# An attention kernel: 512 KB transfers cut into 256 KB halves issued at points of the step, and V's low half subtracted on VectorE from the bank

### Which function is being tuned?

```python
...
qh = proj(q, Wq, bq)     # q, k and v are all ctx
kh = proj(k, Wk, bk)
vh = proj(v, Wv, bv)
scores = jnp.einsum('bnqhd,bnkhd->bnhqk', qh, kh) * scale
scores = scores + jnp.where(km[:, :, None, None, :] > 0, 0.0, NEG)
attn = jax.nn.softmax(scores, axis=-1)
out = jnp.einsum('bnhqk,bnkhd->bnqhd', attn, vh).reshape(N, T, C)
out = out @ W_out.T + b_out
out = out.transpose(0, 2, 1) * masks
...
out = _chunk_attn(ctx, ctx, ctx, masks, W_in, b_in, W_out, b_out) + x
mu = jnp.mean(out, axis=2, keepdims=True)
var = jnp.mean(jnp.square(out - mu), axis=2, keepdims=True)
return (out - mu) * jax.lax.rsqrt(var + EPS)
```

### What was edited?

There are two parts. The context loads, the x loads and the stores of 512 KB are each issued as two halves of 256 KB, and SyncE waits in each step for marks of PE's progress (the scores, the Q or K projection, the V or output projection) before it issues the next of them; the x loads come two steps later, and the mask load (256 KB) stays whole. And ACT makes only the high half of V; DVE, in the even steps and behind the low half of the probabilities, subtracts it from the bank, so that the float32 tile and POOL's subtraction go, and the bank is free when DVE is done.

```diff
                     v, j = (i + 5) // 4, (i + 5) % 4
                     return (k_lo_done, v * G + j + 1) if j < G else (q_lo_done, v * G + j - 1)
                 if late and i % 2 == 1 and -3 <= i <= 2 * UNITS * 2 - 5:
-                    return v_hi_done, (i + 3) // 2 + 1
+                    return v_lo_done, (i + 3) // 2 + 1
                 if late and i % 2 == 0 and i >= 10:
                     return y_masked, (i - 10) // 2 + 1
                 turn -= 3
...
             return at.item(-2, 4, UB, UNITS)
 
         def x_load_of(at):
-            return at.item(7, 4, UB, UNITS)
+            return at.item(9, 4, UB, UNITS)
 
         def rstd_of(at):
             return at.item(28, SB, 1, N)
...
                 t0 = v % UB * UNIT
                 return slice(t0, t0 + UNIT)
 
-            def load_context(at):
+            def load_context(at, g):
                 v = ctx_load_of(at)
-                sp.dma_start(ctx_raw[v % 2][:, :, :], ctx_v[at.b + v // UB, :, :, tokens(v)]) \
+                sp.dma_start(ctx_raw[v % 2][:, g, :], ctx_v[at.b + v // UB, :, g, tokens(v)]) \
                   .then_inc(ctx_loaded[v % 2], 16)
 
             for k, m in enumerate(W_ORDER):
...
                     src = w_in.rearrange("(m t p) c -> m p t c", p=P, t=G)[m, :, :, :]
                 sp.dma_start(w_rows[:, m * G:(m + 1) * G, :], src).then_inc(w_loaded[k], 16)
                 if k == 0:
-                    load_context(At(0, FIRST))
+                    for g in range(G):
+                        load_context(At(0, FIRST), g)
             sp.dma_start(b_in_col[:, :], b_in.rearrange("(t p) -> p t", p=P)).then_inc(b_loaded, 16)
             sp.dma_start(b_out_col[:, :], b_out.rearrange("(t p) -> p t", p=P)).then_inc(b_loaded, 16)
-            registers = [sp.alloc_register(f"wait{k}") for k in range(5)]
 
             def step(at):
-                waits = []
-                v_ctx, v_mask, v_x = ctx_load_of(at), mask_load_of(at), x_load_of(at)
+                v_ctx, v_mask, v_x, bv = ctx_load_of(at), mask_load_of(at), x_load_of(at), out_of(at, 1)
+                if v_ctx is not None and first_unit(at, v_ctx):
+                    v_ctx = None
+                r, j = scores_of(at), qk_of(at)
+                w, y = v_of(at), y_of(at)
+
+                def store(g):
+                    n, v = bv
+                    wait(sp, at, out_done, UB * G, n * UB * G + v * G + g + 1)
+                    sp.dma_start(out_v[at.b + n, :, :, tokens(v)].rearrange("g p t -> p g t")[:, g, :],
+                                 out_tiles[v][:, g, :]).then_inc(stored[v], 16)
+
+                if r is not None:
+
+                    wait(sp, at, scored, SB, r + 1)
                 if v_ctx is not None:
 
-                    waits.append((ctx_lo_done, UB * G, (v_ctx - 1) * G, 1))
-                if v_mask is not None:
-
-                    waits.append((y_masked, UB * G, (v_mask - MASKS + 1) * G, 1))
-                if v_x is not None:
-
-                    waits.append((z_done, UB * G, (v_x - 1) * G, 1))
-                wait_all(sp, at, waits, registers)
-                if v_ctx is not None and not first_unit(at, v_ctx):
-                    load_context(at)
+                    wait(sp, at, ctx_lo_done, UB * G, (v_ctx - 1) * G)
+                    load_context(at, 0)
                 if v_mask is not None:
                     v = v_mask
                     row = masks[at.b + v // UB, :, tokens(v)]
+
+                    wait(sp, at, y_masked, UB * G, (v - MASKS + 1) * G)
                     sp.dma_start(mask[v % MASKS][:, :], row.to_broadcast([P, UNIT])) \
                       .then_inc(mask_loaded[v % MASKS], 16)
                 if v_x is not None:
                     v = v_x
-                    sp.dma_start(x_sb[v % 2][:, :, :], x_v[at.b + v // UB, :, :, tokens(v)]) \
+
+                    wait(sp, at, z_done, UB * G, (v - 1) * G)
+                    sp.dma_start(x_sb[v % 2][:, 0, :], x_v[at.b + v // UB, :, 0, tokens(v)]) \
                       .then_inc(x_loaded[v % 2], 16)
-                bv = out_of(at, 1)
+                if j is not None:
+
+                    wait(sp, at, qk_proj, SB, j + 1)
+                if v_ctx is not None:
+                    load_context(at, 1)
+                if v_x is not None:
+                    v = v_x
+                    sp.dma_start(x_sb[v % 2][:, 1, :], x_v[at.b + v // UB, :, 1, tokens(v)]) \
+                      .then_inc(x_loaded[v % 2], 16)
                 if bv is not None:
-                    n, v = bv
-
-                    wait(sp, at, out_done, UB * G, n * UB * G + (v + 1) * G)
-                    sp.dma_start(out_v[at.b + n, :, :, tokens(v)].rearrange("g p t -> p g t"), out_tiles[v]) \
-                      .then_inc(stored[v], 16)
+                    store(0)
+                if w is not None:
+
+                    wait(sp, at, v_proj, SB // 2, w + 1)
+                elif y is not None:
+                    wait(sp, at, y_proj, UB * G, y + 1)
+                if bv is not None:
+                    store(1)
 
             all_steps(sp, step)
 
             for s in stored:
-                sp.wait_ge(s, 16 * N + 16)
+                sp.wait_ge(s, 32 * N + 32)
 
         @block.gpsimd
         def _(pool):
...
 
                     wait(pool, at, y_masked, UB * G, y + 1)
                     if g == 0:
-                        wait(pool, at, x_loaded[v % 2], UB // 2, v // 2 + 1, 16)
+                        wait(pool, at, x_loaded[v % 2], UB // 2, v // 2 + 1, 32)
                     wait(pool, at, out_done, UB * G, y - 2 * UB * G + 1)
                     pool.tensor_tensor(z_sb[v // UB % 2][:, v % UB, g, :], y_sb[:, :], x_sb[v % 2][:, g, :], ALU.add) \
                         .then_inc(z_done, 1)
 
-                w = v_of(at, 1)
-                if w is not None:
-                    wait(pool, at, v_hi_done, SB // 2, w + 1)
-                    pool.tensor_tensor(v_part(w, LO), v_whole[:, :, :], v_part(w, HI), ALU.subtract).then_inc(v_lo_done, 1)
                 n = rstd_of(at)
                 if n is not None:
 
...
         @block.scalar
         def _(act):
             for s in stored:
-                act.sem_inc(s, 16)
+                act.sem_inc(s, 32)
 
             def split_context(at):
                 v = ctx_split_of(at)
 
-                wait(act, at, ctx_loaded[v % 2], UB // 2, v // 2 + 1, 16)
+                wait(act, at, ctx_loaded[v % 2], UB // 2, v // 2 + 1, 32)
                 wait(act, at, v_proj, SB // 2, 2 * (v - 1))
                 nc.scalar.activation(ctx_hi[v % 2][:, :, :], ctx_raw[v % 2][:, :, :], ACT.Copy) \
                     .then_inc(ctx_hi_done, 1)
...
                     wait(act, at, v_proj, SB // 2, w + 1)
 
                     wait(act, at, attended, SB, 2 * (w - VS) + 2)
-                    nc.scalar.activation(v_part(w, HI), v_tiles(w), ACT.Copy)
-                    wait(act, at, v_lo_done, SB // 2, w)
-                    nc.scalar.activation(v_whole[:, :, :], v_tiles(w), ACT.Copy).then_inc(v_hi_done, 1)
+                    nc.scalar.activation(v_part(w, HI), v_tiles(w), ACT.Copy).then_inc(v_hi_done, 1)
                 r = scores_of(at, 3)
                 if r is not None:
 
...
                         dve.wait_ge(y_bias_ready, 1)
                     dve.scalar_tensor_tensor(out=y_sb[:, :], in0=y_bank_of(y), scalar=y_bias[:, g:g + 1],
                                              in1=mask[v % MASKS][:, :], op0=ALU.add, op1=ALU.mult).then_inc(y_masked, 1)
+                w = v_of(at, 1)
+                if w is not None:
+                    wait(dve, at, v_hi_done, SB // 2, w + 1)
+                    dve.tensor_tensor(v_part(w, LO), v_tiles(w), v_part(w, HI), ALU.subtract).then_inc(v_lo_done, 1)
                 y = y_of(at, 3)
                 if y is not None:
                     v, g = y // G, y % G
```

More of the change, by code:

```diff
@@ L156, in build @@
         v_sb = [sb(f"v_sb{i}", [P, 2, 2, C], F16) for i in range(VS)]
-        v_whole = sb("v_whole", [P, 2, C], F32)
         row_max = [sb(f"row_max{i}", [P, 8], F32) for i in range(2)]
@@ L526, in step @@
                     wait(act, at, rstd_done, 3, 3 * n + 3)
-                    wait(act, at, stored[v], 1, n + 1, 16)
+                    wait(act, at, stored[v], 1, n + 1, 32)
                     for g in range(G):
```

### What does the profiler show before the change?

How to read it: one execution, slowest core, us unless ns; L and a number is a source line. 1 busy time by engine, 2 the same in 40 slices (tenths; PEclk the granted TensorE clock), 3 DMA queues, 4 the chain that set the end, 5 groups by cost and what they waited for, 6 DMA issues and landing times.

```text
span 1189.9 us, 68067 instructions
## 1 busy us (share of the span) xinstructions
PE 1116.5 (94%) x30488; PEld 741.1 (62%) x30488; DVE 1028.4 (86%) x1906; ACT 852.8 (72%) x1482; POOL 887.2 (75%) x840
## 2 busy tenths in 40 slices
PE   7999999999999989999999899999999989899983
PEld 4666666666666666666666566666666656566651
DVE  4989989998998989889889898888988879888993
ACT  5766776777778677776777767767776767767764
POOL 3777877877787777767778777777768767787773
PEclk9999999999999999999999999999999999999997
DMA  4222142324315324242233223233242332423213
GB/s 125 82 84 92 63 148 91 115 96 128 119 56 162 87 88 127 68 142 92 83 127 109 101 92 125 86 127 105 70 145 82 110 105 70 147 85 105 92 57 143
DMA packets 63875, 122.87 MB, mean 103 GB/s; under 512 B 5216, under 2 KB 6240, under 8 KB 63584
## 3 DMA queue, kind: packets, MB, share of 16 engines
q1 hardware_dynamic: 63584, 118.51, 30.6%
HBM read 84.94 MB, written 33.55 MB: 100 GB/s over the span
## 4 chain that ended last, share of the span: by engine, by line
PE 92%; issue 4%; DVE 1%; ACT 1%; POOL 1%; DMA 0%; ACTq 0%; SPq 0%; DVEq 0%; POOLq 0%
PE ring_bank L671 41%; PE ring_bank L789 14%; PE t_bank L744 13%; PE o_bank L730 10%; PE s_bank L707 8%; PE s_bank L698 5%; DMA w_rows<-in_L_xattn_W_in_dram 0%; POOL z_sb L401 0%; DVE probs L586 0%; ACT w_t L529 0%; DVE row_max L573 0%; DVE y_sb L610 0%; DVE row_sum L579 0%; ACT w_rows L529 0%; DVE q_sb L566 0%
## 5 line engine op out<-in xcount | busy, mean ns | idle before, releaser
L441 POOL TENSOR_TENSOR probs<-probs,row_inv 128x512 f32<-128x512 f32 x256 | 273.6, 1069 | 112.1 <-DVE row_inv L593 111.8
L486 ACT ACTIVATE pt_hi<-t_bank 128x512 f16<-128x512 f32 x256 | 154.0, 601 | 240.9 <-PE t_bank L744 240.8
L573 DVE TENSOR_REDUCE row_max<-s_bank 128x8 f32<-128x512 f32 x256 | 176.0, 687 | 62.3 <-PE s_bank L707 61.5
L407 POOL TENSOR_TENSOR v_sb<-v_whole,v_sb 128x512 f16<-128x512 f32 x128 | 148.2, 1158 | 94.3 <-ACT v_whole L480 94.3
L598 DVE TENSOR_TENSOR pt_lo<-t_bank,pt_hi 128x512 f16<-128x512 f32 x256 | 167.2, 653 | 37.2 <-ACT pt_hi L486 36.9
L433 POOL TENSOR_TENSOR ctx_lo<-ctx_raw,ctx_hi 128x512 f16<-128x512 f32 x127 | 145.4, 1166 | 61.5 <-ACT ctx_hi L454 61.5
L401 POOL TENSOR_TENSOR z_sb<-y_sb,x_sb 128x512 f32<-128x512 f32 x128 | 162.8, 1272 | 19.9 <-DVE y_sb L610 19.9
L586 DVE TENSOR_TENSOR probs<-s_bank,row_max 128x512 f32<-128x512 f32 x256 | 174.4, 681 | 0.0
L579 DVE TENSOR_REDUCE row_sum<-probs 128x8 f32<-128x512 f32 x256 | 173.1, 676 | 0.0
L744 PE MATMUL t_bank<-ident,probs 128*128 128x128 f32 x1024 | 168.8, 288 | 4.1 <-issue 3.8
L518 ACT ACTIVATE probs<-probs 128x512 f32<-128x512 f32 x256 | 162.7, 636 | 2.7 <-DVE probs L586 2.7
(11 more groups left out here) (62 smaller groups left out, 2185.7 us busy)
## 6 DMA issues: line engine op xcount, KB each, us to landing
ctx_raw<-in_ctx_dram SPq DMA_DIRECT2D x64, 512.0 KB, 4.9
x_sb<-in_x_dram SPq DMA_DIRECT2D x64, 512.0 KB, 5.7
mask<-in_mask_Bx1x_ff_dram SPq DMA_DIRECT2D x64, 256.0 KB, 5.7
out_dram<-w_rows SPq DMA_DIRECT2D x32, 512.0 KB, 3.1
out_dram<-w_t SPq DMA_DIRECT2D x32, 512.0 KB, 3.2
w_rows<-in_L_xattn_W_in_dram SPq DMA_DIRECT2D x3, 256.0 KB, 5.5
w_rows<-in_L_xattn_W_out_dram SPq DMA_DIRECT2D x1, 256.0 KB, 6.2
b_in_col<-in_L_xattn_b_in_dram SPq DMA_DIRECT2D x1, 3.0 KB, 5.1
```

Source lines behind the costliest of these rows:

```text
L441: pool.tensor_tensor(p3, p3, inv, ALU.mult).then_inc(normed, 1)
L573: dve.tensor_reduce(by_row(row_max[r % 2]), s_rows(), AX.X, ALU.max).then_inc(max_done, 1)
```

### How long did it take before?

| | before |
|---|---|
| median of three runs | 1190.73 us (1181.45 to 1190.78) |
| profiled execution: its own time | 1191.74 us |
| profiled execution: its span | 1189.9 us |
| PE busy | 1116.5 us, 94% |
| DVE busy | 1028.4 us, 86% |
| ACT busy | 852.8 us, 72% |
| POOL busy | 887.2 us, 75% |
| chain of work that ended last | PE 92%, issue 4%, all else 4% |
| DMA, hardware queue of the kernel | 118.51 MB, 30.6% of 16 engines |
| DMA, instruction queues | 4.36 MB, 1.4% of 16 engines |

### Faster or slower?

New time over old: 0.9652, so faster.

The changed kernel takes 1148.22 us (median of four runs, 1147.56 to 1148.57) against 1190.76 us before: a ratio of 0.9652, 95% interval 0.9596 to 0.9709. The profiled execution has a span of 1146.4 us, 43.5 us less than the 1189.9 us of before.

The account below looks back on a forecast made before the run. The prediction took TensorE (PE) to bound the kernel: 1190 us, less 25 us of issue waits, plus 3 us of PE waiting for DVE, gives 1168 us. The stated range was 1146 to 1200 us.

Parts of the forecast that it names:

- PE bounds the kernel: TensorE was taken as the limit: busy for 94% of the span, and 92% of the chain that ended last.
- its idle time put down to "issue": TensorE's idle time in the steady part, 41.2 us in 40 pieces of about 1 us, was what could be won.
- These waits are program blocks behind the kernel's transfers: TensorE's short stalls were read as instruction loads standing behind the kernel's own large transfers, 41.2 us in all.
- the one case that the prediction gave: One TensorE stall falling 1.2 us after a 512 KB store was issued, cited for late instruction loads.
- Halves issued apart should shorten the queue: Splitting the large transfers and issuing the pieces separately should shorten the queue ahead of instruction loads.
- About 60% of the issue waits go: Of TensorE's 41 us of instruction-load stalls, 25 us were expected to disappear.
- the floor that was named: TensorE would end near 1190 - 41 = 1149 us if every instruction-load stall vanished.
- Moving V's low half: Saves POOL 148.2 us and ACT a 0.6 us copy 128 times; off the chain, so no gain counted.
- DVE takes 84 us more: 128 subtractions of 0.653 us bring DVE to 1112 us, mostly filling idle time; TensorE waiting for it costs about 3 us.
- The way to a slower kernel: DVE sets the pace, a third of its 84 us exposed, instruction stalls stay: 1218 us; slower by over 1%: 0.18.

### Why was the prediction right in its mechanism and too small in one term?

The main cause of the measured outcome: before, SyncE, the engine that issues the transfers, issued the context load, the x load and the mask load of a unit, 1280 KB, behind one common wait within about 3 us, often 0.5 us behind a store of 512 KB. The next block of TensorE's (PE's) program came late behind such a burst, and PE stood still for 41.2 us in 40 pieces. Spacing the transfers took that to 3.4 us and the kernel from 1190.76 to 1148.22 us. With V's old path and only the transfers changed the kernel took 1144.85 us; with V's low half on VectorE (DVE) and the old transfers 1188.68 us; with the halves issued back to back at the old places 1176.94 us; with transfers of 512 KB but spaced 1147.89 us.

- PE bounds the kernel, and its idle time put down to "issue" is what can be won: right. PE went from 94% to 97% of the span, and the issue waits account for 37.8 us of the 43.5 us by which the span fell.
- These waits are program blocks behind the kernel's transfers: right, but not by the one case that the prediction gave, a wait 1.2 us behind a store. There the block's packet had landed at 602.78 us, before that store was issued at 602.85 us; what it came behind was a store and the three loads issued from 594.29 to 596.86 us. The evidence for the reading came only afterwards: PE's stalls come at whole multiples of about 253 recorded instructions, nearly all end 7.6 to 10.7 us after a context load was issued, and in all 30 PE goes on 1.2 to 1.6 us after a packet of its instruction queue landed. Stores do have a part: bursts with a store ahead carry 30.2 of the 38.4 us of those stalls.
- Halves issued apart should shorten the queue: right for "apart", while "halves" was not needed. Whole transfers, spaced, reach the same time as halves, spaced.
- About 60% of the issue waits go, 25 us: this is the term that was mis-sized. 92% went, 37.8 us (41.2 to 3.4 us), which is 13 of the 20 us between the forecast of 1168 us and the result. The prediction took the discount without a row for it. The result lies only 2 us above the lower end of the stated range, 1146 us. That it also meets the floor that was named, all such waits gone, 1149 us, is in part chance: 3.4 us of the waits were left and the start and the tail took 4.1 us more, while the terms of the next point and of the last paragraph, in no sum, gave about 10 us.
- The sum also left out that long stalls cost PE its clock afterwards. In the profiled execution of before the granted clock fell after two of them (see the last section); pairs of projection matmuls then started about 0.86 us apart instead of 0.43, four after one stall and two, with the transposes ahead of them, after the other: an estimated 3 us in all.
- Moving V's low half from ScalarE (ACT) and GpSimd (POOL) to DVE gains nothing, since ACT and POOL are not on the chain of work that ended last: right. Alone it gave a ratio of 0.9989 (0.9959 to 1.0018).
- DVE takes 84 us more and, near its limit, costs PE about 3 us: the first half came out smaller, the second stays open. The new subtractions add up to 87.4 us, but DVE's busy time rose by only 52.0 us, from 1028.4 to 1080.4 us: 26 us more of its records overlap than before, and its other instructions got 9.5 us shorter in all. DVE ended at 94% of the span, not 97%. The full change took 1148.22 us, 3.4 us more than the transfers' part alone (1144.85 us), and no run of the one is as fast as the slowest of the other. That would be the cost that was forecast; but they were measured apart, and their ratios to the kernel before, 0.9652 and 0.9634, have overlapping intervals. PE's waits for DVE explain little of it: those for the differences of the softmax went from 2.6 us before to 3.4 us, and were 2.4 us with the transfers' part alone.
- The way to a slower kernel, DVE setting the pace while the issue waits stay, did not happen, even where those waits did stay: with V's low half on DVE and the old transfers there were 39.5 us of them, and the time of before.

The rest is small. From PE's first to its last attention matmul it went from 1133.8 us (35.2 to 1169.0) to 1086.2 us (36.9 to 1123.1), 47.6 us less: 37.8 us of issue waits, some 3 us of clock, and about 7 us that were not assigned to a row. The start and the tail together gave 4.1 us back. One wait of the tail is new: near the end GpSimd (POOL) stands still for 4.4 us, which the profile calls issue. It waits there for the last x load: SyncE issued its halves at 1126.38 and 1126.88 us, behind a half store at 1126.00 us; the second landed 4.8 us after its issue, and POOL's next addition began 0.1 us after that. The run with V's old path has the same wait (4.5 us).

### What carries over to other kernels?

When the busiest engine shows "issue" waits, count its instructions between them: a constant unit points to the program itself arriving late, and the packets of the instruction queue show whether one landed just ahead of each wait's end. Then look at what the DMA queues got in the 10 us before each, and spread transfers that one common wait releases together, each to a mark of that engine's progress; splitting them without spacing was worth 11.7 us here, spacing about 40. Work moved to an engine at 86% of the span can be nearly free if it lands in that engine's waits.

### What did the runs show of the hardware?

A late program block cost more than its wait. The granted clock in the kernel before, in two stretches behind stalls of 1.65 and 3.33 us (stretch, length, busy and count of PE, PEld, DVE, ACT, POOL, then the clock, DMA share, GB/s):

```profile
510.00:515.00 5.00, 3.35 (x59) 1.61 (x48) 2.69 (x6) 2.50 (x6) 3.32 (x4) 0.80 0.29 110
515.00:520.00 5.00, 5.00 (x118) 2.81 (x117) 3.08 (x6) 3.31 (x6) 2.68 (x4) 0.86 0.02 3
965.00:970.00 5.00, 2.62 (x32) 1.64 (x32) 1.46 (x4) 1.26 (x3) 3.26 (x3) 0.70 0.29 108
```

Matmuls in the timeline behind the second stall, at the lower and then at the full level of the clock:

```profile
968.61 1.06 PE L671 MATMUL ring_bank<-ctx_hi,w_hi 128*128 128x512 f16 x2
969.47 1.06 PE L671 MATMUL ring_bank<-ctx_hi,w_lo 128*128 128x512 f16 x2
...
970.79 0.59 PE L671 MATMUL ring_bank<-o_hi,w_hi 128*128 128x512 f16 x2
971.23 0.59 PE L671 MATMUL ring_bank<-o_hi,w_lo 128*128 128x512 f16 x2
```

The pairs start 0.86 us apart and then 0.44: PE went from 1.2 to 2.4 GHz between them. Before the fall it had stood still for the stall; behind the first of the two stalls one pair still followed at 0.43 us, and then the pairs started 0.82 to 0.86 us apart. Not every stall did this: behind that of 1.64 us which ended at 439.34 us the pairs kept 0.43 us. In stretches of 5 us from 40 to 1040 us the kernel before shows a clock under full in four, the kernel with only V's low half moved in nine, the one with halves issued back to back at the old places in three, and the three kernels with spaced transfers in none.
